# Nine of 806 quads of table rows fetched row by row from SP instead of gathered by GpSimd, and index tables loaded later

### What is the reference?

```python
h = relu(layernorm(x))                         # 12500 x 160: 64 scalars, 32 vectors of 3
hr = relu(edge_attr_10 @ W_fc1 / sqrt(10)) * sqrt(2)
w0, w1, w2, w3 = split(hr @ W_fc2 / 10)        # 64, 64, 32, 32 per edge
l0, l1 = linear(h) * node_vec1                 # the node table
y0, y1 = l0[src], l1[src]                      # one table row of 160 floats per edge
m0 = w0 * y0 * e0
m1 = (w1 * y0)[:, :, None] * e1[:, None, :]
m2 = (w2 * e0)[:, :, None] * y1
m3 = w3 * einsum('eud,ed->eu', y1, e1) / sqrt(3)
s0..s3 = segment_sum(m0..m3, dst) / 4
out = x + self_interaction(h) + 0.5 * linear2(s0, s1, s2, s3) * node_vec1 / sqrt(96)
```

### What does the change do?

Nine quads, each 15 quads behind a raw one, are no longer gathered by GpSimd. SP fetches each of their 512 rows with a transfer of its own, one row of 640 bytes to one partition: it loads eight row numbers from a small table in SBUF into eight registers and issues eight transfers whose source address comes from a register. These batches of eight, 64 to a quad, are spread over SP's loop. The rows land in two buffers that are not part of Y (the used-up scale table psc, and half of H). VectorE waits for 256 rows of a half quad at once. Apart from that, the loads of the bounds, positions, bases and destinations move from step 1 of the table's 25 steps to step 8, the index table src from step 6 to step 14, and the check of the indices on VectorE starts at step 11 instead of 6.

```diff
--- before.py
+++ after.py
@@ -11,6 +11,8 @@
 GE = G * 128
 SPAN = 64
 NRAW = 21
+NROW = 9
+RB = 8
 
 
 def plan(n_nodes, n_edges):
@@ -48,6 +50,15 @@
     free = [ready[j] + 6 for j in range(nt - 1) if ready[j + 1] - ready[j] >= 8 and ready[j] + 13 < ng]
     n = min(NRAW, len(free) // 3)
     return [(free[i * len(free) // n], free[i * len(free) // n] + 6) for i in range(n)]
+
+
+def single(n_nodes, n_edges):
+
+    nt, ng = plan(n_nodes, n_edges)
+    raw = [g for k, g in raws(n_nodes, n_edges)]
+    n = min(NROW, len(raw))
+    some = [raw[(i + 1) * len(raw) // n - 1] + 15 for i in range(n)] if n else []
+    return [g for g in some if g < ng - 1]
 
 
 def build(nc, a, n_nodes, n_edges):
@@ -73,6 +84,9 @@
     ready = due(n_nodes, n_edges)
     RAW = raws(n_nodes, n_edges)
     NR = len(RAW)
+    ROW = single(n_nodes, n_edges)
+    row_of = {g: i for i, g in enumerate(ROW)}
+    NRC = -(-len(ROW) * (GE // RB) // 128)
     NRB = 7
     CR = C + 1
     raw_of = {g: r for r, (k, g) in enumerate(RAW)}
@@ -98,6 +112,7 @@
 
         x = sb("x", [128, NT, C])
         src_raw = sb("src_raw", [128, max(NR, 1) * G], i32)
+        src_row = sb("src_row", [128, max(NRC, 1), RB], i32)
         src = sb("src", [128, NG * G], i32)
         rel = sb("rel", [128, NG, G])
         pos = sb("pos", [128, NT, NCH])
@@ -193,6 +208,7 @@
         s_ext = sem("s_ext")
         s_fs = sem("s_fs")
         s_sr = sem("s_sr")
+        s_si = sem("s_si")
         s_rg = [sem(f"s_rg{b}") for b in range(NRB)]
         s_rs = [sem(f"s_rs{b}") for b in range(NRB)]
 
@@ -410,13 +426,14 @@
                     centre(j)
             if q in batch:
                 root(batch[q])
-            if q == 1:
+            if q == min(8, NQ - 1):
+                AC.dma_start(src_row[:, :, :], a["src_row"]).then_inc(s_si, 16)
                 AC.dma_start(bound[:, :, :], a["bound"]).then_inc(s_b, 16)
                 AC.dma_start(pos[:, :, :].bitcast(i32), a["pos"]).then_inc(s_b, 16)
                 AC.dma_start(bas[:, :, :], a["bases"].rearrange("o (g t) -> o g t", t=G).to_broadcast([128, NG, G])
                              ).then_inc(s_b, 16)
                 AC.dma_start(dsti[:, :, :], a["dst_t"].rearrange("p (g t) -> p g t", t=G)).then_inc(s_d, 16)
-            if q == min(6, NQ - 1):
+            if q == min(14, NQ - 1):
                 AC.dma_start(src[:, :], a["src_t"]).then_inc(s_i, 16)
             if q == NQ:
                 AC.wait_ge(s_fl, 2)
@@ -469,7 +486,7 @@
                 deviations(batch[q])
             if q == min(10, NQ - 1):
                 main_weights()
-            if q >= 6:
+            if q >= 11:
                 next(pieces, None)
         for _ in pieces:
             pass
@@ -760,6 +777,9 @@
             s_rt = sem("s_rt")
             s_rk = sem("s_rk")
             s_rp = sem("s_rp")
+            s_rw = [[sem(f"s_rw{i}_{u}") for u in range(2)] for i in range(len(ROW))]
+            lone = [psc[:, :, :].rearrange("p q c -> p (q c)")[:, 0:G * C].rearrange("p (t c) -> p t c", t=G),
+                    H[:, 1, :].rearrange("p (t c) -> p t c", t=G)]
 
             def at(g, d):
 
@@ -774,7 +794,8 @@
 
             def fetched(g, u):
 
-                return 16 * sum(len(tiles(h, u)) for h in range(g % NB, g + 1, NB) if h not in raw_of)
+                return 16 * sum(len(tiles(h, u)) for h in range(g % NB, g + 1, NB)
+                                if h not in raw_of and h not in row_of)
 
             def raw_at(g, d):
 
@@ -783,7 +804,7 @@
 
             table_there()
             for g in range(NG):
-                if g in raw_of:
+                if g in raw_of or g in row_of:
                     continue
                 for u in pairs(g):
                     if g >= NB:
@@ -829,6 +850,36 @@
                     SP.wait_ge(s_rh, 4 * (r - 1))
                     SP.wait_ge(s_ra, r - 1)
                 SP.dma_start(back[:, r % 2, :, :].rearrange("p t c -> p (t c)"), W[r, :, :]).then_inc(s_rl[r % 2], 16)
+
+            def rows(i, b):
+
+                if b == 0:
+                    if i == 0:
+                        SP.wait_ge(s_si, 16)
+                        SP.wait_ge(s_tp, 2 * NQ)
+                        for c in range(3):
+                            SP.wait_ge(s_T[c], 16 * ((NQ + 2 - c) // 3))
+                    if i >= 2:
+                        SP.wait_ge(s_p, 2 * ROW[i - 2] + 2)
+                c, p = divmod(i * (GE // RB) + b, 128)
+                regs = [SP.alloc_register(f"row{i}_{b}_{k}") for k in range(RB)]
+                SP.load(regs, src_row[p:p + 1, c, :])
+                for k in range(RB):
+                    t, n = divmod(b * RB + k, 128)
+                    v = bass.RuntimeValue.of_register_unchecked(regs[k]).with_bounds(min_val=0, max_val=NP - 1)
+                    SP.dma_start(lone[i % 2][n:n + 1, t, :], T[bass.ds(v, 1), :]).then_inc(s_rw[i][t // 2], 16)
+                for r in regs:
+                    SP.free_register(r)
+
+            def batches(g):
+
+                out = []
+                for i, h in enumerate(ROW):
+                    lo, hi = (ROW[i - 1] - 4 if i else 2), h - 4
+                    if lo <= g < hi:
+                        n = GE // RB
+                        out += [(i, b) for b in range((g - lo) * n // (hi - lo), (g + 1 - lo) * n // (hi - lo))]
+                return out
 
             load_e4(0)
             for p in range(3):
@@ -849,6 +900,8 @@
                     load_ea(g // 2 + 4)
                 for j in at(g, 6):
                     store_rows(j)
+                for i, b in batches(g):
+                    rows(i, b)
                 for c in range(NCH):
                     if PAIR and lead[c] == g:
                         SP.wait_ge(s_pl, L - 1)
@@ -957,7 +1010,8 @@
             def weigh(g, u):
                 nt = len(tiles(g, u))
                 w = bank[2 + u][:, 0:192 * nt].rearrange("p (t c) -> p t c", t=nt)
-                y = Y[:, g % NB, 2 * u:2 * u + nt, :]
+                from_ = lone[row_of[g] % 2] if g in row_of else Y[:, g % NB, :, :]
+                y = from_[:, 2 * u:2 * u + nt, :]
                 p = P[:, g % 2, 2 * u:2 * u + nt, :].rearrange("p t (s c) -> p t s c", s=2)
                 V.wait_ge(s_wp, g + 1)
                 V.tensor_tensor(p[:, :, :, 0:64], w[:, :, 0:128].rearrange("p t (s c) -> p t s c", s=2),
@@ -1001,6 +1055,8 @@
                 for u in pairs(g):
                     if g in raw_of:
                         V.wait_ge(s_ro, 5 * raw_of[g] + 5)
+                    elif g in row_of:
+                        V.wait_ge(s_rw[row_of[g]][u], 16 * 256)
                     else:
                         V.wait_ge(s_y[g % NB][u], fetched(g, u))
                     weigh(g, u)
@@ -1302,6 +1358,10 @@
...
+    ROW = single(n_nodes, n_edges)
+    src_row = np.zeros((-(-max(len(ROW) * GE, 1) // (128 * RB)) * 128, RB), np.int32)
+    for i, g in enumerate(ROW):
+        src_row[i * GE // RB:(i + 1) * GE // RB] = src[g * GE:(g + 1) * GE].reshape(-1, RB)
...
```

More of the change, by code:

```diff
@@ L1309, in lay_out @@
     return {
-        "xp": xp, "xa": np.concatenate([xp, avec], axis=1), "src_raw": np.ascontiguousarray(src_raw.T), "avec": np.ascontiguousarray(avec.reshape(NT, 128).T), "src_t": np.ascontiguousarray(src.reshape(-1, 128).T),
+        "src_row": np.ascontiguousarray(src_row.reshape(-1, 128, RB).transpose(1, 0, 2)), "xp": xp, "xa": np.concatenate([xp, avec], axis=1), "src_raw": np.ascontiguousarray(src_raw.T), "avec": np.ascontiguousarray(avec.reshape(NT, 128).T), "src_t": np.ascontiguousarray(src.reshape(-1, 128).T),
         "dst_t": np.ascontiguousarray(dst.reshape(-1, 128).T), "bases": bases.reshape(1, -1), "pos": pos.astype(np.int32),
```

### What does the profiler show before the change?

The page is one execution under the profiler, slowest core; times in us unless marked ns, Lnnn a source line. Parts: engine busy times, 40 slices in busy tenths (PEclk is TensorE's granted clock), DMA queues, the critical chain, the costliest instruction groups (busy, mean ns, idle before and its releaser), DMA issues.

```text
span 4059.9 us, 58504 instructions
## 1 busy us (share of the span) xinstructions
PE 3540.9 (87%) x17464; PEld 1989.5 (49%) x17464; DVE 2055.1 (51%) x7324; ACT 1089.5 (27%) x2487; POOL 3048.8 (75%) x3227
## 2 busy tenths in 40 slices
PE   5798888888888989888888888988889898889888
PEld 4444444444444445454545444544445454545444
DVE  7354545455445545545455454545455454545544
ACT  5222222222222222222222222222222222222222
POOL 6777777777777777777777777777777777777776
PEclk8778878788778878888887887878788787878877
DMA  9555555555555555555555555555555555555554
GB/s 305 147 146 139 140 138 139 138 141 136 138 138 143 136 140 137 142 134 146 130 146 134 142 135 140 141 138 140 137 144 136 141 136 143 135 142 134 143 140 126
DMA packets 724632, 581.06 MB, mean 143 GB/s; under 512 B 395659, under 2 KB 647263, under 8 KB 723935
## 3 DMA queue, kind: packets, MB, share of 16 engines
q0 software_dynamic: 154704, 264.28, 27.3%
q1 hardware_dynamic: 567312, 306.29, 26.9%
q10 hardware_dynamic: 2302, 6.70, 0.4%
HBM read 421.85 MB, written 155.04 MB: 142 GB/s over the span
## 4 chain that ended last, share of the span: by engine, by line
POOL 36%; DMA 22%; PE 17%; issue 14%; DVE 9%; SPq 1%; ACT 0%; DVEq 0%; POOLq 0%; ACTq 0%
POOL R L793 35%; DMA R<-l_table,src 22%; PE bank L1037 7%; DVE R L966 6%; PE bank L617 4%; DVE R L963 3%; PE bank L1050 3%; PE bank L1027 3%; POOL ZD L243 1%; SPq L212 1%; PE bank L660 1%; PE bank L640 0%; DMA raw_rows<-ZD 0%; PE bank L1070 0%; DMA l_table<-ls 0%
## 5 line engine op out<-in xcount | busy, mean ns | idle before, releaser
L793 POOL DMA_INDIRECT R<-l_table,src x3139 | 2967.3, 945 | 956.4 <-issue 811.3
L1037 PE MATMUL bank<-w,hs 100*128 100x192 f32 x6446 | 1612.1, 391 | 459.1 <-DVE R L966 451.2
L1037 PEld LDWEIGHTS bank<-w,hs 100*128 100x128 f32 x6446 | 1252.6, 225 | 973.7 <-issue 921.1
L963 DVE TENSOR_TENSOR R<-bank,R 128x256 f32<-128x256 f32 x1612 | 681.8, 423 | 1868.1 <-PE bank L1037 936.8
L966 DVE TENSOR_TENSOR R<-bank,R 128x192 f32<-128x192 f32 x3224 | 987.2, 348 | 0.0
L873 ACT ACTIVATE E<-bank 128x320 f32<-128x320 f32 x806 | 352.6, 438 | 2187.8 <-PE bank L1050 2144.1
L1050 PE MATMUL bank<-R 128*32 128x320 f32 x6448 | 731.0, 532 | 0.5 <-DVE R L966 0.5
L1027 PE MATMUL bank<-ea,w1s 10*100 10x512 f32 x1612 | 555.6, 771 | 10.6 <-DMA ea<-in_ea_p 9.8
L867 ACT ACTIVATE hs<-bank 100x512 f32<-100x512 f32 x806 | 437.4, 594 | 385.1 <-PE bank L1027 385.1
L617 PE MATMUL bank<-ZD 128*128 128x448 f32 x776 | 411.9, 685 | 0.6 <-issue 0.6
L617 PEld LDWEIGHTS bank<-ZD 128*128 128x128 f32 x776 | 181.0, 247 | 261.3 <-issue 260.4
(11 more groups left out here) (105 smaller groups left out, 850.4 us busy)
## 6 DMA issues: line engine op xcount, KB each, us to landing
s_tiles<-E SPq DMA_DIRECT2D x806, 160.0 KB
R<-l_table,src POOLq DMA_INDIRECT x3139
ea<-in_ea_p SPq DMA_DIRECT2D x403, 96.0 KB
ZD<-s_tiles SPq DMA_DIRECT2D x392, 96.0 KB, 2.5
ZD<-s_tiles SPq DMA_DIRECT2D x392, 80.0 KB, 2.4
ZD<-s_tiles SPq DMA_DIRECT2D x391, 48.0 KB, 3.4
x<-in_xp SPq DMA_DIRECT2D x14, 560.0 KB, 11.3
out<-os SPq DMA_DIRECT2D x98, 80.0 KB
```

What stands on the lines that cost most here:

```text
L793: PL.indirect_dma_start(out=Y[:, g % NB, t, :], out_offset=None, in_=T, in_offset=bass.IndirectOffsetOnAxis(ap=src[:, k:k + 1], axis=0),). ...
L963: V.tensor_tensor(p[:, :, :, 0:64], w[:, :, 0:128].rearrange("p t (s c) -> p t s c", s=2), y[:, :, 0:64].unsqueeze(2).to_broadcast([128, n ...
L1037: m = PE.matmul(b[:, o * 192:(o + 1) * 192], hs[:, g % 4, t * 128:(t + 1) * 128], w2[:, :], start=True, stop=True, skip_group_check=True)
```

### How long did it take before?

| what | value |
|---|---|
| time, median of 3 runs | 4064.79 us (4064.45 to 4065.26) |
| the profiled execution | 4063.68 us, span 4059.9 us |
| granted TensorE clock, mean | 0.812 |
| PE busy | 3540.9 us (87%) |
| GpSimd (POOL) busy | 3048.8 us (75%) |
| VectorE (DVE) busy | 2055.1 us (51%) |
| ScalarE (ACT) busy | 1089.5 us (27%) |
| chain that ended last | POOL 36%, DMA 22%, PE 17%, issue 14%, DVE 9%, SP's queue 1% |

### What happened to the run time?

The kernel now needs 3.1% more time.

The kernel with the change takes 4190.5 us (median of 8 runs, 4181.8 to 4194.8), before 4064.9 us: a ratio of 1.0308, with a 95% interval of 1.0297 to 1.0319. It is 126 us slower, where 48 us less were forecast. The profiled execution has a span of 4183.3 us, 123 us longer than before.

What follows compares the result with a forecast made beforehand. The prediction took GpSimd's gathers as the bound: 4064.8 - 45 (36 gathers) - 5 (later index tables) + 2 (bunching) = 4017 us, with a range of 3998 to 4180 us.

Steps and rivals of the forecast that it cites:

- 4608 rows cost up to 2300 us and SP fits, narrowly, for 2 us of bunching: On SP, 4608 single-row transfers take up to 2300 us against some 2580 us of waits; bunching adds 2 us.
- GpSimd is the bound, and 36 gathers are worth 45 us: GpSimd's gathers bound the kernel; taking away 36 at 1.25 us each saves 45 us, all on the bound.
- TensorE still fits: TensorE's 4.4 us a quad stay under the new mean of about 4.8 us for a quad.
- The later tables give 5 us: Later index tables relieve the transfers of the first 60 us, where GpSimd waited 10.1 us; counted as 5 us saved.
- The way to the other side that was named: At 0.65 us a row SP becomes the bound, stores and loads come late, about 4230 us; slower given 0.33.

### Why was the prediction wrong?

**The main cause.** SP has no time left in six of the nine stretches between the quads that it fetches. A row fetched with its number in a register costs SP 0.56 us (it was occupied for 1247 us before and for 3841 us after, with 4608 rows), a batch of eight 4.5 us. SP's other work takes about 1.45 us a quad. So it needs 5.3 us a quad where the batches come at 0.86 a quad, and 5.0 us at 0.78, while GpSimd needs 4.8 us. Those stretches ran at 5.24 to 5.35 us and at 4.97 us. In a window of 700 us, nearly all of it in such stretches, SP waited 11 us, and 496 us before. SP also issues, in program order, the reloads of the stored sums. They come late, and TensorE waits 675.9 us for them, where it waited 0.6 us before.

Three runs show it. With seven quads instead of nine, at most 0.60 batches a quad, the kernel took 4026.7 us. With nine quads and the row numbers fixed in the program, so that no register was loaded and a batch took SP 2.4 us, it took 4017.9 us. With the same fixed rows cut in two, so that a batch took SP 4.6 us again, it took 4244.8 us, though no byte was added and no register used. That last kernel has 8640 transfers, but the change with its 4608 is slow too, and the same number is fast at 2.4 us a batch.

**"4608 rows cost up to 2300 us and SP fits, narrowly, for 2 us of bunching": this step failed.** The rows cost 174 us over what the kernel takes when it gets the nine quads for nothing (4190.5 against 4016.4 us). The step failed twice. First, the price of a row was bounded by that of a large transfer, 0.50 us, and the register loads were to fit in "a little left". The transfer alone was indeed cheap (228 ns, against 430 to 490 ns). But the load of eight row numbers takes 902 ns, each row has 37 and 29 ns of register work and gaps between, and the row came to 0.56 us, 2594 us in all. The large transfers were also not all of 384 descriptors: the loads of 0.49 us move one run of 160 floats for each of 128 partitions, those of 0.43 to 0.48 us three shorter ones. Second, and this decides, that price was held against SP's waits summed over the whole run, where 0.56 us a row is just the break-even. The batches are not spread evenly over the run: 64 of them share 74 quads in one stretch and 107 in another. The spare time of the sparse stretches can't be used in the dense ones. The diff gives 64 / 74 = 0.86 batches a quad, and 0.86 x 8 x 0.50 + 1.45 = 4.9 us is over GpSimd's 4.8 us even at the price that was assumed.

**"GpSimd is the bound, and 36 gathers are worth 45 us": right.** With nine quads left out of GpSimd's work and not fetched at all, the kernel took 4016.4 us, 48.6 us less than before, of which the 3.6 us measured with the later tables alone leave 45.0 us for the gathers. "Nearly all" of the idle time between gathers was said to be issue; it was 811.3 of 956.4 us, and in the other 145 us GpSimd waited for VectorE. The forecast of 4017 us was this ceiling.

**"TensorE still fits": right.** With the row numbers fixed in the program, TensorE had no wait at the reloads, and with seven quads 17.3 us in all. In the sparse stretches of the change a quad took 4.69 to 4.71 us.

**"The later tables give 5 us": not shown, and too large.** GpSimd entered the main loop 3.5 us earlier with the change. With the later tables alone the kernel took 4061.4 us against 4065.0, with an interval that includes no difference.

**An exact fit is not enough either.** With the nine quads evenly spread (0.74 batches a quad) SP needed about what GpSimd needs, and the kernel took 4084.0 us, still 19 us more than before and 68 us over the ceiling. SP then waited 12 us of 700, and TensorE waited for reloads 92 times, with 98 tiles in all. A likely reason is that SP has no slack to make up for a burst of twelve reloads (6 us), so that each makes something late. This is argued and not shown: no run moved the reloads ahead of the rows in SP's program, or to another engine.

**The way to the other side that was named was the right mechanism.** It put SP as the bound, with late stores and loads, at 4230 us if a row costs 0.65 us, and the outcome slower was given 0.33. The measured 4190.5 us lies near that, but it came at 0.56 us a row, through the dense stretches, which the prediction did not look at.

**A page that bears on it.** The Trainium skill, "Perfetto Trace Analysis", section "What 'DMA-bound' means", names as a bound of its own the DMA sequencer of the issuing engine, when its track is solid transfers, and says that the window shown for them is the generation of descriptors, not the movement of data. The trace agrees that issuing is a bound apart from moving: in the dense stretch SP waited for 11 us of 700, while the DMA engines' share was 0.50. But SP's track is not solid transfers there: of a batch's 4.5 us the eight transfers are 1.8 us, and the register load, the register work and gaps are the rest.

### What carries over to other kernels?

Work moved to an issuing engine has to be budgeted by the stretch, as time for each step of the loop against the step of the bound, and not as a total against the total of its waits. Take the price from instructions of the same kind, count the register load and arithmetic, and leave a margin: with seven quads, at 0.60 batches a quad at most (4.2 us of 4.8), the kernel gained 40 us, and with nine at 0.74 (4.8 of 4.8) it lost 19. Where an engine issues in program order, look which transfer behind the new ones has a deadline; here it is the reload of a tile, and TensorE stops when it is late.

### What did the runs show of the hardware?

- A transfer of one row with its source fixed in the program takes SP 252 ns (median), 0.30 us from one to the next. With the source in a register it takes 228 ns, and 0.41 us from one to the next (median), since 66 ns of register instructions and gaps come with it. The loading of eight registers from SBUF took 902 ns (537 to 1313). Halving a row's bytes made the transfer no cheaper: it took 252 ns again, and 15 of them 4.40 us, 0.29 us each.
- 4608 more transfers of 640 bytes, issued without registers, cost the kernel 1.5 us in all (4017.9 against 4016.4 us), and the ranges of the two overlap (4016.2 to 4019.0, 4015.5 to 4017.0).
- After a long wait TensorE started again at the lower of its two clock levels, 1.2 GHz. At the stall shown above in the trace of the change, the granted clock was 1.00 from 1674 to 1678 us, when it was busy throughout. It was 0.50 from 1686.0 to 1694.9 us, when it was idle, still 0.50 in the first 3 us of the placing matmuls, and 1.00 from 1701.2 us. All placing matmuls took 813 ns in mean, and 685 ns before. This is not what sets the pace of the dense stretches, where SP waited 11 us of 700.
- Over the whole run TensorE's mean granted clock was higher with the change (0.849) and with the rows evenly spread (0.873) than before (0.812), while it waited more. Its busy time fell from 3540.9 to 3204.9 us for the same 17,464 matmuls. Whether that gave back some of the lost time is not shown.
